# Two tiles of the last stage stay in SBUF, weights released chunk by chunk, and two half blocks loaded ahead of four stores

**Profiler page.** One profiled execution on the slowest core, in us unless ns is written; L12 is line 12 of the kernel. 1 busy time (PEld: TensorE's weight loads), 2 busy tenths in 40 slices (PEclk: granted clock), 3 DMA queues, 4 the chain that ended last, 5 costly groups with the idle time before them and its releaser, 6 DMA issues.

```text
span 4522.1 us, 56049 instructions; the slowest of 8 cores (4491.1 to 4522.1 us)
## 1 busy us (share of the span) xinstructions
PE 4254.1 (94%) x20024; PEld 1954.1 (43%) x20024; DVE 2257.5 (50%) x3179; ACT 482.8 (11%) x687; POOL 270.7 (6%) x515
## 2 busy tenths in 40 slices
PE   5999999999999999999999999979999998489975
PEld 3444444444444444444444444434444443344432
DVE  6455454533333333333566666766666668531124
ACT  5212111111111111111000000000000000410012
POOL 0000000000000000000000000000000000000000
PEclk8999999999999999999999999989999999699987
DMA  7778777766666666667787787777677675964568
GB/s 196 134 128 151 121 151 128 130 113 104 102 113 104 101 114 104 101 114 118 176 171 154 164 174 160 172 189 162 161 166 165 161 173 144 290 149 115 116 196 297
DMA packets 143401, 676.27 MB, mean 150 GB/s; under 512 B 16288, under 2 KB 16288, under 8 KB 113696
## 3 DMA queue, kind: packets, MB, share of 16 engines
q0 software_dynamic: 73584, 367.10, 51.1%
q1 hardware_dynamic: 69552, 305.60, 19.6%
HBM read 913.22 MB, written 116.00 MB: 228 GB/s over the span
## 4 chain that ended last, share of the span: by engine, by line
PE 88%; DMA 8%; DVE 2%; issue 1%; SPq 0%; ACT 0%; DVEq 0%; POOL 0%; POOLq 0%; ACTq 0%
PE P L565 45%; PE P L624 35%; PE P L657 7%; DMA xr<-x_in 2%; DMA hs<-sc_blk 1%; DMA Fr<-bb_bc 1%; DMA c0r<-sc_c 1%; DMA W<-w_b_p 1%; DVE X1r L1176 1%; DMA out<-X1r 1%; DMA sc_x<-xr 1%; PE P L662 0%; DVE bn L1147 0%; DVE st L875 0%; DVE xr L1261 0%
## 5 line engine op out<-in xcount | busy, mean ns | idle before, releaser
L624 PE MATMUL P<-ru,hs 128*128 128x512 bf16 x4288 | 969.1, 380 | 33.9 <-DMA hs<-sc_blk 30.7
L1114 DVE TENSOR_TENSOR C<-P,C 128x512 f32<-128x512 f32 x1056 | 712.2, 690 | 505.8 <-PE P L624 504.6
L624 PE MATMUL P<-Tu,hs 128*128 128x512 bf16 x3216 | 733.3, 379 | 0.6 <-DVE C L1114 0.6
L624 PEld LDWEIGHTS P<-ru,hs 128*128 128x128 bf16 x4288 | 420.1, 98 | 543.9 <-issue 40.7
L624 PEld LDWEIGHTS P<-Tu,hs 128*128 128x128 bf16 x3216 | 314.7, 98 | 380.4 <-issue 1.9
L657 PE MATMUL P<-W,X 128*128 128x512 bf16 x1792 | 405.4, 384 | 38.8 <-DMA W<-w_b_p 35.9
L961 DVE TENSOR_TENSOR Ut<-P,Ut 128x512 f32<-128x512 f32 x117 | 80.6, 689 | 532.5 <-PE P L565 532.5
L565 PE MATMUL P<-S2x,Tm 128*128 128x512 bf16 x1376 | 313.1, 381 | 5.5 <-DVE S2x L904 5.5
L565 PE MATMUL P<-A11x,raw 128*128 128x512 bf16 x1376 | 314.1, 382 | 0.8 <-ACT A12x L747 0.8
L565 PE MATMUL P<-A12x,raw 128*128 128x512 bf16 x1376 | 312.9, 381 | 0.0
L565 PE MATMUL P<-S4x,raw 128*128 128x512 bf16 x1376 | 311.0, 379 | 0.0
(11 more groups left out here) (142 smaller groups left out, 2607.8 us busy)
## 6 DMA issues: line engine op xcount, KB each, us to landing
ru<-w_dn_p POOLq DMA_DIRECT2D x268, 512.0 KB, 16.1
hs<-sc_blk SPq DMA_DIRECT2D x268, 448.0 KB, 10.8
raw<-w_fg_p POOLq DMA_DIRECT2D x78, 1024.0 KB, 11.3
raw<-w_fu_p POOLq DMA_DIRECT2D x78, 1024.0 KB, 10.8
sc_blk<-blk SPq DMA_DIRECT2D x67, 896.0 KB, 7.2
W<-w_b_p POOLq DMA_DIRECT2D x64, 512.0 KB, 15.8
xr<-x_in SPq DMA_DIRECT2D x11, 2048.0 KB, 21.4
sc_x<-xr SPq DMA_DIRECT2D x8, 2048.0 KB, 24.2
```

Of the source, the lines that this page charges most:

```text
L624: inst = e.matmul(Pb[banks[BANK[k]][j]][:, :], hs[hidx % 18][:, o:o + 128], w, start=(u == 0 and k in FIRST), stop=(u == np_ - 1), skip_gr ...
L1114: TT(dst, src, dst, ALU.add).then_inc(v3, 1)
```

**Starting point.**

| what | number |
|---|---|
| three timed runs, median (lowest, highest) | 4630.26 us (4516.74, 4865.92) |
| the profiled execution's own time | 4523.67 us |
| its span on the slowest core | 4522.1 us |
| TensorE busy / VectorE busy / ScalarE busy | 94% / 50% / 11% of the span |
| mean granted TensorE clock, of full speed | 0.970 |
| last tile of the sixth group ends (chain of waits) | 4316.2 us |
| last base eviction starts (chain of waits) | 4509.17 us |
| moved by DMA from 4300 us to the end | 55.41 MB, 248 GB/s |
| one load `Fr<-sc_f`, `Fr<-bb_bc`, `X1r<-sc_x` | 1536, 512, 2048 KB |
| one of the four stores of a tile, `out<-X1r` | 512 KB |

**Task.**

```python
x = x + _layernorm(_L0_attn_ref(_layernorm(x), ...))          # x1
def _L0_ffn_ref(x, W_base, b_base, W_router, A, B):
    base = xf @ W_base.T + b_base
    logits = xf @ W_router.T
    rw, sel = jax.lax.top_k(logits, TOP_K)
    ...
    lora = jnp.einsum('ter,te,eor->to', h, w, B) * SCALING
    return (base + lora).reshape(bs, seq, -1)
x = x + _layernorm(_L0_ffn_ref(_layernorm(x), ...))
```

**Modification.**

- The loop order of the last two column groups is by tiles `FIN` = 6, 7, 0, 1, ...; `Fr` now lies where the results of tiles 6 and 7 can stay from the first group on, and their x1 stays in `xr`. Neither goes through HBM. The other six tiles are reloaded, x1 into `xr`, the six groups into `Fr`.
- The bias of groups 6 and 7 is loaded once (`b67`); the output is formed in `Fr` and `X1r` is gone.
- Evictions of groups 6 and 7 wait for the buffer to be stored, no longer for the reload; the reload is waited for by ScalarE and by the last addition.
- The sixth group (c = 5) takes chunk 0 for all 8 tiles, in 8 PSUM banks, then chunk 1, and so on; the eighth group's chunk q, which uses the same buffer, is loaded once chunk q has been used.
- Half blocks 12 and 13 of the second half of the down product are issued ahead of the last four stores of `C`.

```diff
     def sync(e):
         for qp in range(2):
+            if qp == 1:
+                for idx in range(H0[NP] + 12, H0[NP] + 14):
+                    half_block(idx)
             e.wait_ge(v3, v3n(2 * NP - 1, qp, 6, 1))
             for j in range(4):
...
-        for i in range(8):
-            b = i % 2
...
-            if i >= 2:
-                e.wait_ge(v5o, 4 * (i - 2) + 4)
-                e.wait_ge(o_st, 64 * (i - 1))
-            e.dma_start(Fr[b][:, 0:3072], sc_f[i]).then_inc(F_ld[b], 16)
-            e.dma_start(Fr[b][:, 3072:4096], bb_bc[:, 3072:4096]).then_inc(F_ld[b], 16)
-            e.dma_start(X1r[b][:, :], sc_x1[i]).then_inc(X_ld[b], 16)
-            if i >= 1:
-                store_out(e, i - 1)
+        for pos in range(8):
+            store_out(e, pos)
+            if pos < 6:
+                b, i = pos % 2, FIN[pos + 2]
+                e.dma_start(xr[b][:, :], sc_x1[i]).then_inc(X_ld[b], 16)
+                e.wait_ge(o_st[b], 64 * (pos // 2 + 1))
+                e.dma_start(Fr[b][:, 0:3072], sc_f[i]).then_inc(F_ld[b], 16)
     def gpsimd(e):
         for c in range(1, 8):
-            if c >= 2:
+            if 2 <= c < 7:
                 e.wait_ge(p5, 8 * (c - 2) + 8)
             for q in range(8):
+                if c == 7:
+                    e.wait_ge(p5w, q + 1)
     def tensor(e):
+        def base_by_chunks(c):
+            for q in range(8):
+                e.wait_ge(w_ld[c % 2][q], 16 * (c // 2 + 1))
+                for i in range(8):
+                    if q == 0:
+                        free5(N5[c, i])
+                    for kc in range(4 * q, 4 * q + 4):
+                        inst = e.matmul(Pb[BANK5[N5[c, i]]][:, :], x2(i, kc), ...)
+                    if i == 7:
+                        inst.then_inc(p5w, 1)
+                    if q == 7:
+                        low_rank(c, i)
     def scalar(e):
+            if pos >= 2:
+                e.wait_ge(F_ld[pos % 2], 16 * (pos // 2))
     def vector(e):
+        def last_rows(pos):
+            if pos >= 2:
+                e.wait_ge(X_ld[pos % 2], 16 * (pos // 2))
             for q in range(4):
+                e.wait_ge(a5o, 4 * pos + q + 1)
+                part = Fr[pos % 2][:, q * 1024:(q + 1) * 1024]
+                TT(part, part, xr[pos % 2][:, q * 1024:(q + 1) * 1024], ALU.add).then_inc(v5o, 1)
     def evict_base(e, n):
         else:
-            e.wait_ge(F_ld[i % 2], 32 * (i // 2 + 1))
-            src = dst = Fr[i % 2][:, 512 * c:512 * (c + 1)]
+            e.wait_ge(b67_ld, 16)
+            if pos >= 2:
+                e.wait_ge(o_st[pos % 2], 64 * (pos // 2))
+            src = b67[:, (c - 6) * 512:(c - 5) * 512]
+            dst = Fr[pos % 2][:, 512 * c:512 * (c + 1)]
```

More of the change, by code:

```diff
@@ L117, in build_core_program @@
          for s in range(2)]
-    Fr = [at("Fr0", 122880, 4096), at("Fr1", 139264, 4096)]
-    X1r = [at("X1r0", 155648, 4096), at("X1r1", 95232, 4096)]
-    fe = [at("fe%d" % i, (49152, 155648)[i // 4] + 2048 * (i % 4), 512) for i in range(8)]
+    Fr = [at("Fr0", 155648, 4096), at("Fr1", 95232, 4096)]
+    fe = [at("fe%d" % i, 49152 + 2048 * i, 512)[:, :] for i in range(4)]
+    fe += [Fr[i // 2][:, 3072 + 512 * (i % 2):3584 + 512 * (i % 2)] for i in range(4)]
+    b67 = at("b67", 87040, 1024)
     bfl = at("bfl", 87040, 4096, BF16)
@@ L163, in build_core_program @@
     X_ld = [S("x1_loaded_%d" % i) for i in range(2)]
-    o_st = S("out_stored")
+    o_st = [S("out_stored_%d" % i) for i in range(2)]
+    b67_ld = S("last_bias_loaded")
     p0 = S("pe_turns")
@@ L172, in build_core_program @@
     p5 = S("pe_base")
+    p5w = S("pe_weights_used")
     v0 = S("dve_stats")
@@ L287, in build_core_program, with fe5, store_out @@
     OP = {1: 0, 2: 1, 4: 2, 5: 3, 6: 4, 7: 5, 3: 6}
[L290 to L299, removed]
+    FIN = (6, 7, 0, 1, 2, 3, 4, 5)
+    ORDER5 = [(c, i) for c in range(6) for i in range(8)]
+    ORDER5 += [(c, i) for i in FIN for c in (6, 7)]
+    N5 = {ci: n for n, ci in enumerate(ORDER5)}
+    BANK5 = [3 + n % 2 for n in range(8)] + [n % 5 for n in range(32)]
+    BANK5 += [(5, 6, 7, 0, 1, 2, 3, 4)[n % 8] for n in range(24)]
+    BEFORE5 = [max([m for m in range(n) if BANK5[m] == BANK5[n]], default=-1)
+               for n in range(64)]
+    def fe5(c, i):
+        m = 6 * c + i
+        return fe[m if m < 4 else 4 + m % 4]
     RB = ((2, 0), (2, 1), (2, 2), (5, 0), (6, 0), (6, 1), (6, 2), (7, 0))
     C0BUF = (0, 1, 0, 1, 0, 1, 2, 3)
-    ORDER5 = [(c, i) for c in range(6) for i in range(8)]
-    ORDER5 += [(c, i) for i in range(8) for c in (6, 7)]
     END3 = 28 * NG
-    def store_out(e, i):
-        t = TILES[i]
+    def store_out(e, pos):
+        t = TILES[FIN[pos]]
         for q in range(4):
-            e.wait_ge(v5o, 4 * i + q + 1)
+            e.wait_ge(v5o, 4 * pos + q + 1)
             e.dma_start(out_hbm[t * 128:(t + 1) * 128, q * 1024:(q + 1) * 1024],
-                        X1r[i % 2][:, q * 1024:(q + 1) * 1024]).then_inc(o_st, 16)
+                        Fr[pos % 2][:, q * 1024:(q + 1) * 1024]).then_inc(o_st[pos % 2], 16)
     def sync(e):
@@ L361, in sync @@
                     half_block(idx)
-        for idx in range(H0[NP] + 12, H0[2 * NP]):
+        for idx in range(H0[NP] + 14, H0[2 * NP]):
             half_block(idx)
@@ L381, in store_f @@
             c, i = ORDER5[n]
+            m = 6 * c + i
             e.wait_ge(v5e, n + 1)
[L383 to L390, removed]
+            e.dma_start(sc_f[i][:, c * 512:(c + 1) * 512], fe5(c, i)).then_inc(
+                (f0_st if m < 4 else f_st)[m % 4], 16)
@@ L391, in sync @@
+        for i in range(6):
+            e.wait_ge(c_ld, 16 * (i + 2))
+            e.wait_ge(v4, 2 * i + (1 if i < 4 else 2))
+            e.dma_start(c0r[C0BUF[i + 2]][:, :], sc_c0[i + 2]).then_inc(c_ld, 16)
             e.wait_ge(v4, 2 * i + 2)
             e.dma_start(sc_x1[i], xr[i % 3][:, :]).then_inc(x_st[i % 3], 16)
[L393 to L399, removed]
+        for n in range(48):
+            if n % 8 < 6:
+                store_f(n)
@@ L400, in sync @@
             if n % 8 == 7 and n < 40:
+                e.wait_ge(v5e, n + 1)
                 e.dma_start(bias[:, :], bb_bc[:, (n // 8 + 1) * 512:(n // 8 + 2) * 512]).then_inc(
                     bi_ld, 16)
+        e.wait_ge(p5, 48)
+        e.dma_start(b67[:, :], bb_bc[:, 3072:4096]).then_inc(b67_ld, 16)
         for j in range(4):
             e.wait_ge(f0_st[j], 16)
-            e.wait_ge(f_st[j], 16 * 11)
-        e.wait_ge(v5n, 48)
+            e.wait_ge(f_st[j], 16 * 8)
         for j in range(3):
-            e.wait_ge(x_st[j], 16 * (3 if j < 2 else 2))
@@ L424, in sync @@
-        store_out(e, 7)
-        e.wait_ge(o_st, 64 * 8)
+            e.wait_ge(x_st[j], 32)
+        for pos in range(8):
[5 more added lines that the diff above has]
+                e.dma_start(Fr[b][:, 0:3072], sc_f[i]).then_inc(F_ld[b], 16)
+        for b in range(2):
+            e.wait_ge(o_st[b], 64 * 4)
@@ L642, in turns, with free5 @@
                 inst.then_inc(p4, 1)
+        def free5(n):
+            if BEFORE5[n] >= 0:
+                e.wait_ge(v5e, BEFORE5[n] + 1)
         def base(c, i):
[L645 to L653, removed]
+            n = N5[c, i]
+            free5(n)
             for kc in range(HC):
-                if i == 0 and kc % 4 == 0:
+                if (n < 48 and i == 0 or n in (48, 49)) and kc % 4 == 0:
                     e.wait_ge(w_ld[c % 2][kc // 4], 16 * (c // 2 + 1))
-                e.matmul(Pb[bank5(n)][:, :], x2(i, kc),
+                e.matmul(Pb[BANK5[n]][:, :], x2(i, kc),
                          W[c % 2][kc // 4][:, (kc % 4) * 512:(kc % 4 + 1) * 512],
@@ L661, in low_rank @@
         def low_rank(c, i):
-            e.matmul(Pb[bank5(n5(c, i))][:, :], hwT[:, i * 128:(i + 1) * 128],
+            e.matmul(Pb[BANK5[N5[c, i]]][:, :], hwT[:, i * 128:(i + 1) * 128],
                      bfl[:, c * 512:(c + 1) * 512], start=False, stop=True,
                      skip_group_check=True).then_inc(p5, 1)
+        def base_by_chunks(c):
[5 more added lines that the diff above has]
+                    for kc in range(4 * q, 4 * q + 4):
+                        inst = e.matmul(Pb[BANK5[N5[c, i]]][:, :], x2(i, kc),
+                                        W[c % 2][q][:, (kc % 4) * 512:(kc % 4 + 1) * 512],
+                                        start=(kc == 0), stop=False, skip_group_check=True)
+                    if i == 7:
+                        inst.then_inc(p5w, 1)
+                    if q == 7:
+                        low_rank(c, i)
         def turn_hw(h):
@@ L701, in tensor @@
         low_rank(0, 5)
-        for c, i in ORDER5[6:]:
+        for c, i in ORDER5[6:40]:
+            base(c, i)
+            low_rank(c, i)
+        base_by_chunks(5)
+        for c, i in ORDER5[48:]:
             base(c, i)
@@ L832, in scalar @@
         choice(e, 1)
-        for i in range(8):
-            b = 6 * (i % 2)
-            e.wait_ge(v5c, 5 * i + 3)
```

(62 more changed lines are left out.)

**Outcome.** Run time went down by 1.4%.

The changed kernel takes 4456.25 us in the median of four runs. The ratio to the kernel before is 0.9864, with a 95% interval of 0.9836 to 0.9893, so about 61 us less (0.0136 x 4520; by the interval 48 to 74). The median of before that was measured with it, 4573.5 us, contains disturbed executions that the ratio leaves out; its lowest is 4516.27 us.

A forecast was written before the change was run, and what follows sets the result against it. TensorE was taken to bound the base stage through the sixth group, then the weights' wait and a circle of output, reload and last addition. 4520 - 57 (last stage) - 18 (half blocks) = 4445 us, range 4405 to 4495.

The forecast's parts named there:

- within 2%: Whole kernel: the time stays within 2% of the kernel before; chance 0.65, against 0.33 faster and 0.02 slower.
- the term for the half blocks: Middle of the down product: half blocks behind four stores held TensorE 23.9 us; 18 us counted back.
- The last stage, forecast 57 us: After the sixth group: most of the weights' wait goes, bytes pace tiles at 17 to 20 us; end near 4465, not 4522.
- the lower bound of 112 us for the bytes: Last stage from the first output at about 4343 us: 38.8 MB take 112 to 133 us.
- The strongest way to the other side: Sixth group and last stage: two weight sets with stores starve TensorE, reloads keep a 22 us circle; 4525 us.
- a circle of 22 us a tile: Last stage: reloads starting only once an output has landed keep output, reload and last addition at 22 us a tile.

**Why the forecast of the time came near, and where it was off.**

The forecast was 4445 us, 75 us under 4520, with a range of 4405 to 4495 and "within 2%" as the likeliest outcome. Measured were 4456.25 us and a ratio of 0.9864 (0.9836 to 0.9893), about 61 us. The direction and the range held. The size was too large: a ratio of 0.9834 (4445 / 4520) lies just outside the interval.

**The main cause of the gain is the last stage**, from the end of the sixth column group to the end. It shrank from 205.7 to 146.6 us, 59.1 of the 67.2 us between the two profiled spans. Before, TensorE waited 28.1 us there for the eighth group's weights, at a granted clock of 0.70; now it waits for none of them, and the tiles that follow come every 18.5 instead of 21.5 us.

- **The step that failed is the term for the half blocks.** Two half blocks are now loaded ahead of four stores of `C` in the middle of the down product. The forecast counted 18 us back of TensorE's wait of 23.9 us there, and said itself that the row copies must still wait for the four stores. The mechanism is right, the term was mis-sized: the interval from the first copy to the end of the down product shrank by 10.1 us, from 831.7 to 821.6. TensorE still waited 11.3 us, 9.0 for half blocks and 2.3 for a copy that waited for a store; counting 18 back had left room for 5.9. With those four stores left out the interval was 813.5 us and TensorE waited 5.7. The stores and the half blocks share a DMA that stood at 0.97 in this stretch before and at 1.01 after, so about half of the wait that was left belongs to the stores; why 5.4 us for half blocks stay without them is open. The size is seen on one chip as well: 831.2 us in a kernel with the old order (only the weights early), and 822.5, 823.3 and 825.4 in three kernels with the new one (weights late, x1 reloaded behind, x1 not reloaded), 6 to 9 us less.
- **The last stage, forecast 57 us, measured 59.1.** The forecast said that the wait for the weights would mostly go and that the DMA bytes would then pace the outputs at 17 to 20 us a tile instead of the 14.2 of the products. Both are seen: TensorE ran on into the seventh group without a gap, and from the fourth to the eighth tile the DMA share was 1.01 at 318 GB/s. The 38.8 MB from the first output on take 122 us at that rate; from the first output's issue, 24.2 us into the stage (forecast 27), to the end it was 122.3. With the six reloads of x1 left out TensorE was busy without a gap and the stage took 127.2 us, so the bytes are the limit. By the Trainium skill, DMA: Bandwidth & Descriptors, section Specifications, HBM gives a core about 358 GB/s. The measured 318 lies below it; at the page's figure 5.8 MB would be an estimated 16 us a tile.
- **Two readings of the forecast were wrong and did not move its sum.** It said that TensorE stands still for the seventh and eighth groups' weights for 41.93 us. That is the time from the issue of the eighth group's last weights to their landing; the seventh group's were there, TensorE worked during part of it and waited 28.1 us. And 291 GB/s at a share of 0.83 scale to 351 GB/s, not to 345, which would shorten the lower bound of 112 us for the bytes by 2.
- **The strongest way to the other side did not come.** It held that two sets of weights would starve TensorE inside the sixth group. The DMA share there rose from 0.51 to 0.86 and TensorE stayed busy for all of the stretch. Its second half held that a circle of 22 us a tile would stay; it became 18.5.
- **The 42 us of the chain are not what the early weights are worth.** With only these weights loaded late again, they stood in the chain with 22 us, TensorE waited 10.1, and the stage was 18.2 us longer; with the early weights alone added to the kernel before, the stage was 30.7 us shorter. The ratios to the kernel before on the same chip give 14 and 23 us. The forecast made no such split, but its sum allowed for it by charging the later bytes. The wait had hidden the first two tiles' reloads, 4 MB a tile, which shared DMA with the weights; taken alone it became a wait of 19.48 us for a reload.
- **The rest of the stage** is worth 28 to 41 us: 175.05 - 146.6 with the early weights, 205.7 - 164.8 without; the ratios, less 10 us for the half blocks, give 29 and 37. Of it, the two resident tiles are 10.7 us (stored and reloaded after all, the stage took 157.3 us). They save less than their 7.3 MB at 318 GB/s, 23 us, because DMA had been at a share of 0.36 in the 29 us after the sixth group. Issuing the x1 reload ahead of the wait for the stored output is worth 9.0 us by the stage, and 5.3 against a kernel on the same chip: put behind, with the same bytes, it left DMA at 0.82 and a tile at 20.2 us. The forecast charged fewer bytes and a fuller DMA together and did not see that this order fills it. Before the change the bias came with each tile, the share was 0.81 from 4373 to 4503 us and a tile took 21.5 us. So, by an estimate from these spacings, about 1.3 of the 3.0 us a tile come from fewer bytes and the rest from the fuller DMA, with a few tenths open, as the traces are of different chips. What the bias loaded once gives, and what the evictions give that no longer wait for a reload, was not separated.
- **About 2 us** of the two spans' difference went the other way: 2.8 lost ahead of the down product's second half, where nothing was changed, and 0.8 gained behind it.

57 + 18 = 75 was forecast, 59.1 + 10.1 less 2 is 67 in the traces. The timed ratio says 61, with 67 inside its interval.

**What to carry to other kernels.**

When the engine that waits is freed, price the rest of the stage by DMA bytes over the bandwidth that the trace shows at full share, and look where DMA had been idle: here 7.3 MB moved into such a stretch cost 10.7 us and not 23. A DMA piece in the chain of waits is the time to its landing, not the engine's wait, and it hides other transfers: 42 us in the chain were 28 us of TensorE's waits, and 14 to 31 us in the runs. Moving one transfer ahead of another on a full DMA paid only the difference between the two waits (23.9 us against 11.3). Where DMA isn't full, issue a reload whose buffer is already free ahead of the wait for a store.

**What was not expected of the hardware.**

- The same 5.8 MB a tile took 18.5 us with the x1 reload issued ahead of the wait and 20.2 behind it; the stores landed in 12.5 to 14.3 us behind the two reloads against 10.9 to 12.9, where a faster landing had been expected. Part of this can be the chip: with the x1 reload ahead, the kernel with the eighth group's weights late took 19.35 us a tile on the chip of the 20.2, and its stores from the second turn on 12.7 to 13.5 us.
- The last of the eight weight chunks landed 22 us after its issue beside few other loads, and 42 us beside the reloads of two tiles.
- With the eighth group's weights late again the full DMA gave 298 to 312 GB/s and 19.35 us a tile (4380.36 to 4457.76 us over four tiles), against 318 GB/s and 18.5 us, so the rate differs by some per cent between these runs:

```profile
4399.00:4419.00 20.00, 20.00 (x94) 9.11 (x93) 8.26 (x14) 4.84 (x5) 0.00 (x0) 1.00 1.00 298
```
